# The position stage of an attention and expert kernel: unnormalised weights, sums from head columns, transfers for the masked keys and values

## What was changed

It shortens the stage's pipeline by one step (`DEPTH` 2 to 1). The exponentials are turned without being divided. The product with the values now has the turned weights as its stationary operand and 64 values and four columns of ones by key head as its moving one, so its last four columns are the sums; VectorE takes their reciprocals and multiplies the 64 columns by them, and TensorE turns that result into the layout that the projection reads, in sixteen small products a step. The masked keys and values of two steps are kept in buffers blanked outside their heads; from the third step on eight transfers a step fill the heads' parts, in place of VectorE's products with the mask. The residual is added by GpSimd into the stored tile, in place of a TensorE product with the identity and a ScalarE copy. Copies by ScalarE, loads and stores take both groups at once. In the opening the sum of the two parts of a row, which was stored as one part, is not formed any more; the first part is stored as it is.

```diff
-DEPTH = 2
+DEPTH = 1
...
+    c[:, C_KEY:C_N] = p[:, None] // S == np.arange(NKV)
...
+            def key_heads(j):
+                after(sp, pe_did["score"], j - 2, U2 - 1)
+                after(sp, pe_did["vT"], j - 2, U2 - 1)
+                for g in range(NKV):
+                    rows = slice(g * HD, (g + 1) * HD)
+                    sp.dma_start(kvd[j % 2][rows, :, g * TG * S:(g + 1) * TG * S],
+                                 pr.pairs[rows, j, U2 * DC * P:].rearrange("p (u n) -> p u n", u=U2)
+                                 ).then_inc(kv_in[j % 2], 16)
+                    rows = slice(KV1 + g * HD, KV1 + (g + 1) * HD)
+                    sp.dma_start(kvd[j % 2][rows].rearrange("p u n -> p (u n)").rearrange("p (m n) -> p m n", n=P)
+                                 [:, :, g * S:(g + 1) * S], pr.kv[rows, j]).then_inc(kv_in[j % 2], 16)
+            def step(k):                                   # SP
+                if k + 2 <= LAST:
+                    key_heads(k + 2)
+                if k >= 1:
+                    after(sp, pool_did["res"], k - 1, U2 - 1)
+                    if k + 1 <= LAST:
+                        load(k + 1)
+                    store(k - 1)
...
             def step(k, has):                              # GpSimd
...
-                        g.tensor_tensor(pw[k % 2][u][:], pw[k % 2][u][:], den[:, u, :].unsqueeze(2)
-                                        .broadcast_to([P, TG * NKV, S]), ALU.mult).then_inc(pool_did["soft"], 1)
+                    after(pool, dve_did["h1"], k - 1, U2 - 1)
+                    g.tensor_tensor(res[:], h1[:, :, 0:D], x12[(k - 1) % 2][:, :, 0:D], ALU.add
+                                    ).then_inc(pool_did["res"], 2)
...
             def step(k, has):                              # TensorE: scores of k, then
+                if has(k - 1):
+                    after(pe, act_did["ao"], k - 2, U2 - 1)
+                    for u in places:
+                        after(pe, dve_did["norm"], k - 1, u)
+                        for t in range(TG):
+                            for jp in range(2):
+                                rows = slice(jp * KV1, (jp + 1) * KV1)
+                                ins = t_.matmul(ps_v[1][rows].rearrange("p (u h t s) -> p u t h s", u=U2, h=2, t=TG)[:, u, t],
+                                                ao[rows, u, t * KV1:(t + 1) * KV1],
+                                                pr.cst[rows, C_ID + jp * KV1:C_ID + (jp + 1) * KV1]
+                                                .rearrange("p (h s) -> p h s", h=2), start=True, stop=True)
+                        ins.then_inc(pe_did["turn"], 1)
+                for u in places:
+                    if has(k):
+                        after(pe, act_did["exp"], k, u)
+                        ...                                # turns pw[u] into ps_w[u]
+                    if has(k - 1):
+                        after(pe, act_did["ao"], k - 1, U2 - 1)
+                        after(pe, dve_did["h1"], k - 2, u)
+                        ...                                # projects aoT[:, u] into ps_h[u]
-                        for t in range(TG):
-                            ins = t_.matmul(ps_w[u][:, t * P:(t + 1) * P], vb[(k - 1) % 2][u][:, t, :],
-                                            pwT[u][:, t].rearrange("p j s -> p (j s)"), start=True, stop=True)
+                        for t in range(TG):
+                            ins = t_.matmul(ps_w[u][:, t * VN:(t + 1) * VN], pwT[u][:, t].rearrange("p j s -> p (j s)"),
+                                            vb[:, u, t, :], start=True, stop=True)
                         ins.then_inc(pe_did["av"], 1)
...
-                        t_.matmul(ps_h[u][:, 0:D], pr.ident, rows12(k - 2, u)[:, 0:D], start=False, stop=True,
-                                  skip_group_check=True).then_inc(pe_did["res"], 1)
...
             def step(k, has):                              # VectorE
+                if norm:                                   # norm = has(k - 1)
+                    out = [ps_w[u][:, 0:TG * VN].rearrange("p (t n) -> p t n", t=TG) for u in places]
+                    for u in places:
+                        after(dve, pe_did["av"], k - 1, u)
+                        after(dve, dve_did["norm"], k - 2, u)
+                        v.reciprocal(rden[:, u, :].rearrange("p (t g) -> p t g", t=TG), out[u][:, :, KV1:VN]
+                                     ).then_inc(dve_did["rden"], 1)
+                        advance()
+                    for u in places:
+                        after(dve, dve_did["rden"], k - 1, u)
+                        after(dve, pe_did["turn"], k - 2, u)
+                        v.tensor_tensor(ao[:, u, :].rearrange("p (t g d) -> p t g d", t=TG, g=NKV),
+                                        out[u][:, :, 0:KV1].rearrange("p t (g d) -> p t g d", g=NKV),
+                                        rden[:, u, :].rearrange("p (t g) -> p t g", t=TG).unsqueeze(3)
+                                        .broadcast_to([P, TG, NKV, HD]), ALU.mult).then_inc(dve_did["norm"], 1)
+                        advance()
...                                                        # shift of k - 2, maximum and subtraction of k
-                if has(k + 1):
+                if k + 1 < 2:
                     for u in places:
                         heads(k + 1, u)
...                                                        # h1, statistics of k - 1 (before: of k - 2)
-                        v.tensor_reduce(den[:, u, :], pw[k % 2][u][:], AX.X, ALU.add).then_inc(dve_did["sum"], 1)
...
             def step(k, has):                              # ScalarE
+                exponentials(0)
+                if has(k - 1):
+                    after(act, pe_did["turn"], k - 1, U2 - 1)
+                    after(act, pe_did["h"], k - 2, U2 - 1)
+                    a.copy(aoT[:].rearrange("p u n -> p (u n)"), ps_v[1][:]).then_inc(act_did["ao"], 2)
+                exponentials(1)
+                turned_weights(0)
+                ...                                        # values of k
+                turned_weights(1)
```

In the opening:

```diff
+                        sp.dma_start(dst[seq(k - 1, u)][:, :, 0:D], x12[u][:, :, 0:D]).then_inc(stored1[u], 16)
...
-                        v.tensor_tensor(total12[u], x12[u][:, :, 0:D], x12[u][:, :, D:2 * D], ALU.add
-                                        ).then_inc(dve_did["sum"], 1)
```

More of the change, by code:

```diff
@@ L112, in constants @@
     c[:, C_PLACE:C_UPTO] = p[:, None] + np.arange(TB)[None, :] * P
-    c[:, C_UPTO:C_N] = [16 * sum(SIZE[n] // P for n in range(side, m, 2))
+    c[:, C_KEY:C_N] = p[:, None] // S == np.arange(NKV)
+    c[:, C_UPTO:C_KEY] = [16 * sum(SIZE[n] // P for n in range(side, m, 2))
                         for side in range(2) for m in range(1 - side, NBLK + side, 2)]
@@ L469, in opening @@
         pe_did = {n: sem(f"pe_{n}_") for n in "layer extra qT nT x1T score v kv q pT x2 y".split()}
-        dve_did = {n: sem(f"dve_{n}_") for n in "x1 layer extra qT nT x1T max rden u kv st mv shift sum v pT".split()}
+        dve_did = {n: sem(f"dve_{n}_") for n in "x1 layer extra qT nT x1T max rden u kv st mv shift v pT".split()}
         act_did = {n: sem(f"act_{n}_") for n in "layer qT nT x1T exp v uh q pT x2 nrm".split()}
@@ L1039, in step @@
                         dve.wait_ge(x_in[u], 16 * k)
-                        after(dve, dve_did["sum"], k - 2, u)
+                        if k > 1:
+                            dve.wait_ge(stored1[u], 16 * (k - 1))
                         for r in range(TC):
@@ L1192, in rows_and_experts @@
         KV1 = NKV * HD
[L1194 to L1198, removed]
+        pass_by = lambda name, shape: passing.enter_context(nc.sbuf_tensor(name, shape, F32))
+        qg = pass_by("qg", [KV1, U2, TG, JQ * S])
+        kvd = [pass_by(f"kvd{n}", [P, U2, NKV * TG * S]) for n in range(2)]
+        pw = brief("pw", [P, TG * NKV, S])
         pwT = brief("pwT", [P, TG, JQ, S])
-        vb = [brief(f"vb{n}_", [P, TG, P]) for n in range(2)]
+        VN = KV1 + NKV
+        vb = pass_by("vb", [P, U2, TG, VN])
+        ao = pass_by("ao", [P, U2, TG * KV1])
         passing.close()
@@ L1204, in rows_and_experts @@
         w2l1 = sb("w2l1", [P, PIECES, PIECE], F32R)
-        sb("spare", [P, U2 * E])
         pr.logits = sb("logits", [P, G, E])
[L1208 to L1212, removed]
+        aoT = sb("aoT", [P, U2, TG * 2 * S])
+        x12 = [sb(f"xg{n}", [P, U2, D + WIDE]) for n in range(2)]
+        h1 = sb("h1", [P, U2, WIDE])
+        res = sb("res", [P, U2, D])
+        nmax, rden = (sb(n, [P, U2, TG * NKV]) for n in ("gmax", "grden"))
         stats = sb("stats2", [P, U2, 6])
@@ L1216, in rows_and_experts @@
         warm = sb("warm", [P, 2])
[L1219 to L1223, removed]
+        x_in, kv_in, stored = sems("g_x_in"), sems("g_kv_in"), sem("g_stored")
+        pe_did = {n: sem(f"gpe_{n}_") for n in "score vT wT av turn h".split()}
```

(142 more changed lines are left out.)

211 lines of the change are left out of this document (81 added, 130 removed).

## What the kernel has to compute

```
def _L0_ffn_ref(hidden_states, ...):          # S = 32 rows, B = 256 positions, H = 256
    NH, NKV, E, K = (16, 4, 8, 2)
    ...
    scores = jnp.einsum('bgqsd,bgtd->bgqst', qb, kb) * scale
    scores = jnp.where(causal, scores, jnp.finfo(scores.dtype).min)
    attn = jax.nn.softmax(scores, axis=-1)
    ao = jnp.einsum('bgqst,bgtd->bgqsd', attn, vb)
    ...
    proj = jnp.einsum('sbh,oh->sbo', ao, proj_weight)
    h1 = hidden_states + proj
    ln2 = _layer_norm(h1, ln2_weight, ln2_bias)
    logits = ln2.reshape(-1, H) @ router_weight
    ...                                       # top 2 of 8 experts, two-layer experts
    return h1 + moe_out.reshape(S, B, H)
```

## Baseline

| what | value |
|---|---|
| time, median of 3 runs | 1155.13 us |
| lowest and highest run | 1151.75 and 1768.98 us |
| span of the profiled execution (it sits at the lowest run) | 1151.4 us |
| PE busy over the span | 1086.0 us, 94% |
| DVE busy | 919.8 us, 80% |
| ACT busy | 811.8 us, 71% |
| POOL busy | 550.9 us, 48% |
| mean granted TensorE clock | 0.981 of full speed |

### One profiled run, no edit

One profiled execution on the slowest core, in us unless ns is written; L12 is line 12 of the kernel. 1 busy time (PEld: TensorE's weight loads), 2 busy tenths in 40 slices (PEclk: granted clock), 3 DMA queues, 4 the chain that ended last, 5 costly groups with the idle time before them and its releaser, 6 DMA issues.

```text
span 1151.4 us, 25041 instructions
## 1 busy us (share of the span) xinstructions
PE 1086.0 (94%) x8034; PEld 995.3 (86%) x8036; DVE 919.8 (80%) x2311; ACT 811.8 (71%) x1840; POOL 550.9 (48%) x504
## 2 busy tenths in 40 slices
PE   6899999999999889999999998899999999999995
PEld 4699999999999678888787776788999999999995
DVE  6767877877776569999999987998777777778772
ACT  2467776777776569888888887766757777777761
POOL 0021221212212223378887776488865646655556
PEclk9999999999999879999999999899999999999998
DMA  8532443533521203245445476478787878776754
GB/s 305 121 100 97 149 124 116 156 116 115 156 78 60 76 29 101 85 150 164 151 146 160 152 213 225 115 200 222 183 194 192 202 192 206 187 189 163 196 125 58
DMA packets 119019, 171.82 MB, mean 149 GB/s; under 512 B 14508, under 2 KB 90188, under 8 KB 118860
## 3 DMA queue, kind: packets, MB, share of 16 engines
q1 hardware_dynamic: 92300, 136.00, 37.7%
q0 software_dynamic: 26592, 34.24, 16.0%
HBM read 104.04 MB, written 67.97 MB: 149 GB/s over the span
## 4 chain that ended last, share of the span: by engine, by line
PE 33%; DVE 14%; issue 8%; ACT 4%; POOL 3%; DMA 3%; POOLq 0%; SPq 0%; ACTq 0%; DVEq 0%
PE gh L184 4%; PE gh L183 4%; PE gh L182 4%; PE gw L1547 3%; POOL out_rows L1465 2%; PE gw L182 2%; PE gw L183 2%; PE gw L184 2%; PE gv L184 2%; PE gv L182 2%; PE gv L183 2%; DVE gden L1976 2%; DMA out_rows<-y,row 2%; PE gs L1513 2%; PE gs L190 1%
## 5 line engine op out<-in xcount | busy, mean ns | idle before, releaser
L1465 POOL DMA_INDIRECT out_rows<-y,row x142 | 240.0, 1690 | 154.6 <-DVE y L2119 80.2
L182 PE MATMUL gh<-w2h,hh 128*128 128x256 f32 x568 | 161.8, 285 | 3.5 <-issue 2.6
L184 PE MATMUL gh<-w2h,hl 128*128 128x256 f32 x568 | 161.6, 285 | 0.0
L183 PE MATMUL gh<-w2l,hh 128*128 128x256 f32 x568 | 161.6, 285 | 0.0
L1659 ACT ACTIVATE xh<-gs,ln 128x512 fp32r<-128x512 f32 (+1 forms) x78 | 53.4, 736 | 112.0 <-PE gs L190 112.0
L1435 POOL DMA_INDIRECT slot_rows<-kept,slot x104 | 108.3, 1041 | 28.8 <-issue 28.8
L182 PEld LDWEIGHTS gh<-w2h,hh 128*128 128x128 f32 x568 | 109.8, 193 | 5.1 <-issue 4.0
L183 PEld LDWEIGHTS gh<-w2l,hh 128*128 128x128 f32 x568 | 109.8, 193 | 1.1
L184 PEld LDWEIGHTS gh<-w2h,hl 128*128 128x128 f32 x568 | 109.7, 193 | 0.0
L941 POOL TENSOR_TENSOR layer_low<-whole,layer_high 128x528 fp32r<-128x528 f32 x32 | 41.7, 1327 | 127.9 <-ACT layer_high L859 127.9
L2012 DVE TENSOR_TENSOR hl<-h,hh 128x512 fp32r<-128x512 f32 (+1 forms) x156 | 91.3, 636 | 6.9 <-ACT h L1680 4.8
(11 more groups left out here) (392 smaller groups left out, 3891.3 us busy)
## 6 DMA issues: line engine op xcount, KB each, us to landing
w1e<-in_moe_w SPq DMA_DIRECT2D x39, 512.0 KB, 6.1
w2e<-in_moe_w SPq DMA_DIRECT2D x39, 512.0 KB
xr<-slot_rows SPq DMA_DIRECT2D x32, 532.0 KB, 5.7
xg<-x_rows SPq DMA_DIRECT2D x62, 260.0 KB, 2.9
x_rows<-x SPq DMA_DIRECT2D x32, 264.0 KB, 2.9
xT<-in_xT SPq DMA_DIRECT2D x32, 256.0 KB, 2.7
x<-in_x SPq DMA_DIRECT2D x32, 256.0 KB, 3.4
out_rows<-res SPq DMA_DIRECT2D x64, 128.0 KB, 2.4
```

What stands on the lines that cost most here:

```text
L182: nc.tensor.matmul(out, at_a(ah), at_b(bh), start=first, stop=False, skip_group_check=True)
L183: nc.tensor.matmul(out, at_a(ah), at_b(bl), start=False, stop=False, skip_group_check=True)
L184: return nc.tensor.matmul(out, at_a(al), at_b(bh), start=False, stop=last, skip_group_check=True)
L1465: g.indirect_dma_start(out=out, out_offset=bass.IndirectOffsetOnAxis(ap=row[m % NR][:, t:t + 1], axis=0), in_=y[m % 2][:, t, :], in_offset ...
```

## Measured

Run time went up by 1.9%.

The changed kernel takes 1172.53 us (median of 4 runs, 1170.31 to 1176.15) against 1153.44 us before: a ratio of 1.0193, 95% interval 1.0153 to 1.0233. It is slower by 1.9%; as the interval reaches over 2%, a loss of more than 2% is neither shown nor ruled out. The ratio is that of the fast runs and not the quotient of the two medians, as one of the four runs before took 1768.98 us. The profiled execution spans 1170.0 us.

The account below looks back on a forecast made before the run. VectorE's queue, TensorE close behind, was taken to bound the kernel before, a loop of hand-overs after. Steps of about 8.8 us gain nothing, the shorter pipeline's end some 6 us: 1148 us, 80% range 1113 to 1180 us.

Parts of the forecast that it names:

- VectorE's queue sets the step before: Position stage before: VectorE, busy 58.7 of 60 us, sets the 8.84 us step, with TensorE (55.0) close behind.
- VectorE loses 1.8 us a step: Position stage: VectorE loses fills and row sums, 2.7 us a step, and gains two reciprocal products, about 0.9 us.
- A loop of reciprocals, products, shift (0.4 us), maximum and subtraction, exponential, copy, projections and statistics: Position stage, one step deep: chain over VectorE, ScalarE and TensorE, 8.5 us before hand-overs and routing, about 8.8 expected.
- its term for the shift: VectorE's shift in the position stage's loop, taken as 0.4 us of the loop's 8.5 us.
- The step of 8.8 us without the hold: Position stage: a step expected at about 8.8 us, so no gain there against 8.84 us before.
- TensorE loses 0.6 us a step, to about 8.0 us: Position stage: residual products (1.0 us) go, 2.05 us attention products halve their moving columns, sixteen turns add 1.3 us.
- The added transfers do not bind: Position stage: eight added transfers a step have two steps to land and should not bind.
- Some 6 us from the shorter pipeline's end: End of the position stage: the pipeline, one step shorter, saves some 6 us in all.
- The opening's saved additions hide behind TensorE: Opening: VectorE loses additions, which its busier TensorE hides; no gain was put on them.
- The other side named, a fall to 1122 us: Position stage: hand-overs hide behind score products, step falls to TensorE's 8.0 us; chance 0.33 of over 2% faster.
- the rival that came true, a longer step: Slower side of the forecast: no mechanism or time given, only chance 0.21 of slower by over 2%.

## Review

### Why the prediction was wrong

The prediction said 1148 us, about as before, against 1155.13 us then known. The kernel became slower by 1.9%, at 1172.53 us, inside the range but on the other side. The main cause is one operation that the prediction gave no price: the residual sum on GpSimd. It lasts 1.26 us, and while it runs it holds a small VectorE operation that stands ahead of the maximum: in 17 of 32 steps the layer norm's shift, which then takes 1.17 us instead of 0.16, in the others a routing operation. With the sum done by VectorE instead, in time in which it had waited, the shift took 0.16 us in the mean and the kernel 1149.62 us, a ratio to before of 0.9973 (0.9944 to 1.0003). An idle sum of zeros put back on GpSimd cost 13.7 us again.

A shift started 0.1 us behind the sum and ended with it (551.67 and 551.66 us), while the maximum and the subtraction, which read PSUM, kept their 0.68 and 0.69 us beside such a sum. The Trainium skill, "SBUF — State Buffer", section "Who interferes with whom", states that a VectorE instruction with two SBUF inputs contends with a GpSimd instruction that reads SBUF, and that the port pair they share is an exclusive lock. These traces agree: the shift reads two operands from SBUF, and so does the sum.

Point by point:

- *VectorE's queue sets the step before.* The reading stands for the kernel before: 58.7 of 60 us busy, though no run tested it. It says nothing of the kernel after, where VectorE is busy 46.0 of 60 us and the order in its queue matters instead.
- *VectorE loses 1.8 us a step.* The direction was right; the two products with the reciprocals took 0.40 us each, the forecast 0.43.
- *A loop of reciprocals, products, shift (0.4 us), maximum and subtraction, exponential, copy, projections and statistics comes to 8.5 us before hand-overs, and the step to about 8.8 us.* This is the step that failed, in its term for the shift. No row stood behind the 0.4 us. The shift took 1.17 us where the sum held it and 0.69 us in the mean, and in the other steps the sum held routing operations, to which the loop gave no time: one comparison took 0.99 us in the mean instead of 0.22, a cast 0.58 instead of 0.20. The step came out at 9.51 us, 0.7 us longer than forecast. Before, the shift's mean was 0.66 us against 0.16 us for the same form in the opening, while GpSimd multiplied the weights: that gap was there to be read. So the hold is not new; in the changed kernel the step follows it, and whether it did before was not tested.
- *The step of 8.8 us without the hold.* With the sum on VectorE a step took 8.82 us, but that it meets the forecast is in part luck. In steps without routing it took 8.35 us, which is TensorE's own work and not the loop. The loop can be estimated from such steps: 8.96 us with a shift of 1.18 us in the changed kernel (513.41 to 522.37 us) and 8.74 us with one of 0.95 us under the idle sum (548.55 to 557.29 us) both leave 7.8 us for the rest. By this estimate, with a shift of 0.4 us it would have been 8.2 us, hand-overs included, where the forecast had 8.5 us without them.
- *TensorE loses 0.6 us a step, to about 8.0 us.* The 8.0 us does not come out of the rows, which have 55.0 of 60 us busy, 8.1 us a step before, and so 7.5 us after. The products with the values were mis-sized: with 68 moving columns instead of 128 they took 119 ns each instead of 128, so 16 of them saved 0.15 us and not the 1 us of half the columns. Each still loads 128 stationary columns. The turns took 1.15 us (forecast 1.3), a little more than the residual products that went (1.03). With the sum on VectorE, TensorE ran a step without a gap in 8.34 us. A step without routing took 8.32 us before (438.10 to 446.42 us), so there the change gains nothing even without the hold. The Trainium skill, "TensorE: Matmul & The Clock Gate", section "LDWEIGHTS (loading the stationary operand)", puts a load at its columns divided by 1.2, in ns, which makes 107 ns for 128 columns (an estimate from that page). The measured 119 ns would fit a load that sets the pace, but no run changed the loaded columns alone, so this is not shown.
- *The added transfers do not bind.* No engine waits for them between 500 and 600 us after. They were not taken away in a run.
- *Some 6 us from the shorter pipeline's end.* From the last score product to the end it is 474.6 us before, 476.9 after, 472.9 with the sum on 8 columns, 471.0 with it on VectorE, and 470.9 with an idle sum on GpSimd besides. At most 3.7 us were gained, none in the kernel as changed, and the spread between the runs is as large as the gain.
- *The opening's saved additions hide behind TensorE.* The stage began at 402.7 us before and 398.3 after, but between 398.3 and 408.5 us in runs whose opening is the same as after, so nothing can be told from it.
- *The other side named, a fall to 1122 us,* looked at hand-overs only, and so the rival that came true, a longer step, was given no time.

TensorE's own work was not the limit of the changed kernel: 0.9 us a step of products that nobody reads, put ahead of its wait, left the time at 1166.44 us, no longer than without them, and cut that wait from 11.8 to 1.6 us per 100 us. The granted clock took a smaller part in the loss, some 3 us: it was 0.97 between 450 and 500 us and between 560 and 620 us, and 1.00 in both with those products and with the sum on VectorE. It fell right behind waits of TensorE for the exponential, so it may itself follow from the hold; that was not tested apart. Where the sum stands on GpSimd matters, but no place that was tried was free: ahead of the variance it held the routing's scan (1.28 instead of 0.29 us; 1175.77 us in all, with a granted clock down to 0.94 in one stretch), behind the first maximum a routing comparison (0.88 instead of 0.21 us; 1159.23 us).

### What to carry to other kernels

That an engine is idle does not make it free to move an operation there: look at what VectorE runs at that time from SBUF alone, and what stands behind it in the queue. A hold of this kind does not show as a wait in the profile but as a busy instruction that is too long for its shape, so compare a small operation's time with that of the same form elsewhere in the trace, by the mean where the hold falls on different operations in different steps. Do not expect a matrix product to halve with its moving columns: here 68 instead of 128 saved 7%, with 128 stationary columns loaded either way.

### What the runs showed of the hardware

- The hold hit a shift of 128 x 2 elements (0.16 to 1.16 us), a scan (0.29 to 1.28), a comparison of 128 x 64 (0.22 to 0.99 in the mean) and a cast of 128 x 16 to int32 (0.20 to 0.58 in the mean). Batch-norm statistics on 128 x 256 from SBUF ran beside the sum in their usual 0.41 us.
- GpSimd's sum of two SBUF tiles of 128 x 512 took 1.26 us, in place on one tile 1.03 us; VectorE's took 0.68 us.
- Thirty-two products of 64 x 64, two to each of the sixteen turns of a step and alternating between the halves of the rows, took 1.15 us together, 36 ns each, where products with 128 stationary columns and 68 moving ones took 119 ns each.
